# Attention and ternary FFN on eight cores: FFN groups moved between the heads, loads and stores reordered, thresholds inside attention, first compare on VectorE

### What is the reference?

```python
    def _L0_attn_ref(x, Wq, bq, Wk, bk, Wv, bv, Wo, bo):
        B, T, H = (2, 2048, 2048)
        NH = 16
        HS = H // NH
        ROPE_BASE = 10000.0

        def apply_rope(x):
            hs = x.shape[-1]
            t = jnp.arange(x.shape[2], dtype=jnp.float32)
            inv_freq = 1.0 / ROPE_BASE ** (jnp.arange(0, hs, 2, dtype=jnp.float32) / hs)
            ang = t[:, None] * inv_freq[None, :]
            cos, sin = (jnp.cos(ang), jnp.sin(ang))
            x1, x2 = (x[..., 0::2], x[..., 1::2])
            out_even = x1 * cos - x2 * sin
            out_odd = x1 * sin + x2 * cos
            return jnp.stack([out_even, out_odd], axis=-1).reshape(x.shape)
        Bsz, Tl, h = x.shape
        q = (x @ Wq + bq).reshape(Bsz, Tl, NH, HS).transpose(0, 2, 1, 3)
        k = (x @ Wk + bk).reshape(Bsz, Tl, NH, HS).transpose(0, 2, 1, 3)
        v = (x @ Wv + bv).reshape(Bsz, Tl, NH, HS).transpose(0, 2, 1, 3)
        q = apply_rope(q)
        k = apply_rope(k)
        scale = 1.0 / math.sqrt(HS)
        attn = jnp.einsum('bhqd,bhkd->bhqk', q, k) * scale
        attn = jax.nn.softmax(attn, axis=-1)
        tril = jnp.tril(jnp.ones((Tl, Tl), dtype=attn.dtype))
        attn = attn * tril[None, None, :, :]
        out = jnp.einsum('bhqk,bhkd->bhqd', attn, v)
        o = out.transpose(0, 2, 1, 3).reshape(Bsz, Tl, h)
        return o @ Wo + bo

    def _L0_ffn_ref(x, w_fc, w_proj):
        B, S, D, H = (8, 4096, 2048, 5120)

        def ternarize_weight(w):
            abs_mean = jnp.maximum(jnp.mean(jnp.abs(w)), 1e-05)
            thr = 0.7 * abs_mean
            one = jnp.ones((), dtype=w.dtype)
            q = jnp.where(w > thr, one, jnp.where(w < -thr, -one, jnp.zeros((), dtype=w.dtype)))
            return w + jax.lax.stop_gradient(q * abs_mean - w)
        h = jnp.einsum('bsd,hd->bsh', x, ternarize_weight(w_fc))
        h = jnp.square(jax.nn.relu(h))
        return jnp.einsum('bsh,dh->bsd', h, ternarize_weight(w_proj))

    x = L0_attn_x
    # --- layer 0 (prb) ---
    xn = _layernorm(x, axis=-1)
    x = x + _L0_attn_ref(xn, L0_attn_Wq, L0_attn_bq, L0_attn_Wk, L0_attn_bk, L0_attn_Wv, L0_attn_bv, L0_attn_Wo, L0_attn_bo) + _L0_ffn_ref(xn, L0_ffn_w_fc, L0_ffn_w_proj)
    return x
```

### What does the change do?

- `head_groups`, `windows`: the number of F groups in each window is changed. Heads 0 to 14 had 157 groups and have 138, the last head had 3 and has 18, the tail had none and has 4. A group T (the one matmul that sums the absolute sums over the partitions) joins window 1.
- First stage: the third tile of `x` is loaded ahead of the biases, and the second block of value weights waits for that tile; the first eight value groups come in another order (`v_item`); the small constants are loaded at tile 8.
- Key stage: weight loads are issued at other points, and the stores of the rotated keys move from SyncE's queue to GpSimd's. The keys of head 0 are loaded inside the key stage.
- Thresholds: the sums, the T matmul, the thresholds and the root are done in slots of the first windows of attention. The first scores wait for 8 rotated tiles and for single evacuations, where they waited for all of them and for the thresholds.
- The first compare of each FFN block moves from GpSimd to VectorE, two slots ahead of the second one.

```diff
@@ -105,6 +105,28 @@
 
 
 
+def v_item(gi):
+
+    if gi < 8:
+        return gi % 4, gi // 4
+    if gi < 64:
+        return gi // 2, gi % 2
+    return (gi - 64) % 32, 2 + (gi - 64)//32
+
+
+def v_pair(s):
+
+    if s < 4:
+        return s % 2, s // 2
+    if s < 32:
+        return s // 2, s % 2
+    return (s - 32) % 16, 2 + (s - 32)//16
+
+
+V_ITEMS = [v_item(gi) for gi in range(128)]
+V_STORES = [v_pair(s) for s in range(64)]
+
+
 def rope_item(r):
 
     if r < 2:
@@ -141,12 +163,12 @@
 
     if h < NH - 1:
         proj = ((0, 1), (2,), (3,), (4,), (5,), (6,), (7,), ())
-        ffn = (1, 1, 1, 2, 1, 2 if h % 2 else 1, 1, 2)
+        ffn = (0, 1, 1, 2, 1, 2 if h % 5 == 4 else 1, 1, 2)
         if h == 0:
-            ffn = (0, 0, 1, 2, 2, 2, 1, 2)
+            ffn = (0, 0, 1, 2, 1, 2, 1, 2)
     else:
         proj = ((),) * 8
-        ffn = (2, 2, 2, 2, 2, 2, 2, 2)
+        ffn = (2, 2, 2, 3, 2, 3, 2, 2)
     return proj, ffn
 
 
@@ -155,7 +177,7 @@
     out, f = [], 0
     for wdw in range(NWIN):
         h, k = wdw // 8, wdw % 8
-        groups = []
+        groups = [("T", 0, 1.0)] if wdw == 1 else []
         if h < NH:
             proj, ffn = head_groups(h)
             for m in proj[k]:
@@ -223,11 +245,11 @@
             if kind == "F" and idx % 4 == 0:
                 started[idx // 4] = 8*wdw
     for fb in range(NFB):
-        free = FINISH["F", 4*(fb - 2) + 3] + 1 if fb >= 2 else 0
-        a = max(free, started[fb] - 16, 0)
-        assert a + 4 <= started[fb], (fb, a, started[fb])
+        free = FINISH["F", 4*(fb - 2) + 3] + 1 if fb >= 2 else FINISH["T", 0] + 4
+        a = max(free, started[fb] - 12)
+        assert a + 3 <= started[fb], (fb, a, started[fb])
         first.setdefault(a, []).append(fb)
-        second.setdefault(a + 4, []).append(fb)
+        second.setdefault(a + 2, []).append(fb)
     return first, second
 
 
...
@@ -361,12 +383,14 @@
         def sync_first(sy):
             sy.dma_start(out=x_t[0][:], in_=d["xp"][0:128, :]).then_inc(sem["x0"], 16)
             sy.dma_start(out=x_t[1][:], in_=d["xp"][128:256, :]).then_inc(sem["x1"], 16)
+            sy.dma_start(out=x_t[2][:], in_=d["xp"][256:384, :]).then_inc(sem["x2"], 16)
             sy.dma_start(out=bvq[:], in_=d["bvb"][:, 0:1024]).then_inc(sem["bv"], 16)
-            sy.dma_start(out=bqc[:], in_=d["bqc"]).then_inc(sem["const"], 16)
-            sy.dma_start(out=bkc[:], in_=d["bkc"]).then_inc(sem["const"], 16)
-            sy.dma_start(out=mk2[:].rearrange("p s k -> p (s k)"), in_=d["mk2"]).then_inc(sem["const"], 16)
-            sy.dma_start(out=x_t[2][:], in_=d["xp"][256:384, :]).then_inc(sem["x2"], 16)
             for t in range(NTB):
+                if t == 8:
+                    sy.dma_start(out=bqc[:], in_=d["bqc"]).then_inc(sem["const"], 16)
+                    sy.dma_start(out=bkc[:], in_=d["bkc"]).then_inc(sem["const"], 16)
+                    sy.dma_start(out=mk2[:].rearrange("p s k -> p (s k)"),
+                                 in_=d["mk2"]).then_inc(sem["const"], 16)
                 sy.wait_ge(sem["xn"], t + 1)
                 side, i = (xown, t) if t < 16 else (xoth, t - 16)
                 sy.dma_start_transpose(out=side[:, :, i*128:(i+1)*128],
...
@@ -398,20 +421,8 @@
                         sy.wait_ge(sem[f"vst{b}"], v_final[b])
                     sy.dma_start(out=cos_w[:], in_=d["cos2"][:, 0:OWN]).then_inc(sem["cos_w"], 16)
                     sy.dma_start(out=sin_w[:], in_=d["sin2s"][:, 0:OWN]).then_inc(sem["cos_w"], 16)
-
-                r = (e - 64)//2 - 3
-                if e % 2 == 1 and 0 <= r < NROPE:
-                    kind, h, half = rope_item(r)
-                    if kind == "O":
-                        sy.wait_ge(sem["rope"], r + 1)
-                        sy.dma_start(out=k_scr[h, :, half*1024:(half+1)*1024],
-                                     in_=ke[r % 4][:]).then_inc(sem[f"kst{r % 4}"], 16)
-                        stored = r
-            for r in range(stored + 1, NROPE):
-                kind, h, half = rope_item(r)
-                sy.wait_ge(sem["rope"], r + 1)
-                sy.dma_start(out=k_scr[h, :, half*1024:(half+1)*1024],
-                             in_=ke[r % 4][:]).then_inc(sem[f"kst{r % 4}"], 16)
+                if e == 100:
+                    load_head(sy, 0)
 
         def load_head(sy, h):
             for half in range(2):
...
@@ -556,20 +566,15 @@
                             in_=d["wv"][q, :, c*2048:(c+1)*2048]).then_inc(sem[f"wv{q}{c}"], 16)
 
         def store_v(g, s):
-            if s < 32:
-                m, q = s // 2, s % 2
-            else:
-                m, q = (s - 32) % 16, 2 + (s - 32)//16
+            m, q = V_STORES[s]
             side, bb = m // 8, m % 8
-            if s < 32:
-                g.wait_ge(sem["vev"], 4*m + 3 + q)
-            else:
-                g.wait_ge(sem["vev"], 64 + 2*(s - 32) + 2)
+            g.wait_ge(sem["vev"], V_ITEMS.index((2*m + 1, q)) + 1)
             g.dma_start(out=v_scr[4*q:4*q+4, :, (4*bb + 2*side)*128:(4*bb + 2*side + 2)*128]
                         .rearrange("h p c -> p h c"), in_=vst[s % 4][:]).then_inc(sem[f"vst{s % 4}"], 16)
 
         def gpsimd_first(g):
             load_wv(g, 0)
+            g.wait_ge(sem["x2"], 16)
             load_wv(g, 1)
             for s in range(32):
                 if s == 28:
@@ -585,30 +590,30 @@
                 store_v(g, s)
             g.wait_ge(sem["vg"], 128)
             g.dma_start(out=wq_t[:], in_=d["wq"][0]).then_inc(sem["wq"], 16)
-            for r in range(NROPE):
-                g.wait_ge(sem["kev"], 2*(r + 1))
-                b = r % 4
-                g.dma_start(out=ksw[b][0:64, :], in_=ke[b][64:128, :]).then_inc(sem[f"sw{b}"], 16)
-                g.dma_start(out=ksw[b][64:128, :], in_=ke[b][0:64, :]).then_inc(sem[f"sw{b}"], 16)
-                kind, h, half = rope_item(r)
-                if kind == "O" and half == 1 and h + 2 < NH:
-                    if h == 0:
-                        g.wait_ge(sem["kqg"], 8)
-                    else:
-                        g.wait_ge(sem["kqg"], 2*r + 2)
-                    g.dma_start(out=wk_t[h % 2][:], in_=d["wk"][h + 2]).then_inc(sem[f"wk{h % 2}"], 16)
+            for r in range(NROPE + 3):
+
+                h = {4: 2, 6: 3}.get(r, (r - 2)//2)
+                if r in (4, 6) or (r >= 10 and r % 2 == 0 and h < NH):
+                    g.wait_ge(sem["kqg"], 2*r)
+                    g.dma_start(out=wk_t[h % 2][:], in_=d["wk"][h]).then_inc(sem[f"wk{h % 2}"], 16)
+                if r < NROPE:
+                    b = r % 4
+                    g.wait_ge(sem["kev"], 2*(r + 1))
+                    g.dma_start(out=ksw[b][0:64, :], in_=ke[b][64:128, :]).then_inc(sem[f"sw{b}"], 16)
+                    g.dma_start(out=ksw[b][64:128, :], in_=ke[b][0:64, :]).then_inc(sem[f"sw{b}"], 16)
+                if r >= 3 and rope_item(r - 3)[0] == "O":
+                    kind, h, half = rope_item(r - 3)
+                    g.wait_ge(sem["rope"], r - 2)
+                    g.dma_start(out=k_scr[h, :, half*1024:(half+1)*1024],
+                                in_=ke[(r - 3) % 4][:]).then_inc(sem[f"kst{(r - 3) % 4}"], 16)
 
         def gpsimd_second(g):
             g.wait_ge(sem["kqg"], 16)
             g.dma_start(out=wq_t[:], in_=d["wq"][1]).then_inc(sem["wq_b"], 16)
             g.wait_ge(sem["kqg"], NKQ - 4)
             g.dma_start(out=wk_t[0][:], in_=d["wk"][1]).then_inc(sem["wk_b"], 16)
-            g.wait_ge(sem["th"], 1)
-            for b in (2, 3):
-                g.wait_ge(sem[f"kst{b}"], kst_count(32 + b))
             proj = at_slot("P", 2)
             square = at_slot("F", 2)
-            tern_first, tern_second = tern_slots()
             for slot in range(8*NWIN + 8):
                 for m in proj.get(slot, ()):
                     hn, gi = m // 8 + 1, m % 8
@@ -630,12 +635,6 @@
                         g.wait_ge(sem[f"hst{f % 4}"], 16*(f//4))
                     g.tensor_tensor(h_t[f % 4][:], relu_t[f % 2][:], relu_t[f % 2][:],
                                     ALU.mult).then_inc(sem["sq"], 1)
-                for fb in tern_first.get(slot, ()):
-                    g.wait_ge(sem["fc"], 16*(fb + 1))
-                    if fb >= 2:
-                        g.wait_ge(sem["fg"], 4*(fb - 1))
-                    g.tensor_scalar(qfc[fb % 2][:], fcst[:], thr[:, 1:2], None,
-                                    ALU.is_lt).then_inc(sem["lt"], 1)
 
         def load_wo(g, q):
             if q == 0:
@@ -664,14 +663,9 @@
 
         def v_evac(v, gi):
 
-            if gi < 64:
-                t, q = gi // 2, gi % 2
-                s = 2*(t//2) + q
-                bcol = q*512
-            else:
-                t, q = (gi - 64) % 32, 2 + (gi - 64)//32
-                s = 32 + (gi - 64)//2
-                bcol = (q - 2)*512
+            t, q = V_ITEMS[gi]
+            s = V_STORES.index((t//2, q))
+            bcol = (q % 2)*512
             v.wait_ge(sem["vg"], gi + 1)
```

(73 more changed lines are left out.)

### What does the profiler show before the change?

How to read it: one execution, slowest core, us unless ns; L and a number is a source line. 1 busy time by engine, 2 the same in 40 slices (tenths; PEclk the granted TensorE clock), 3 DMA queues, 4 the chain that set the end, 5 groups by cost and what they waited for, 6 DMA issues and landing times.

```text
span 3644.7 us, 49039 instructions; the slowest of 8 cores (3596.1 to 3644.7 us)
## 1 busy us (share of the span) xinstructions
PE 3232.9 (89%) x15618; PEld 1517.7 (42%) x15618; DVE 2081.2 (57%) x3453; ACT 1539.1 (42%) x2764; POOL 677.4 (19%) x603
## 2 busy tenths in 40 slices
PE   5999999979998988999889899898952999997999
PEld 2444444434444444444444444444420444443444
DVE  3643444457788877888787787777864222322000
ACT  2432223336666666666666666666760000000000
POOL 0111111122222222223222222222100111001110
PEclk9999999989999999999999999999975999998999
DMA  9999999856777677666867676777557878768653
GB/s 228 275 220 273 271 258 276 246 144 132 157 149 150 132 147 155 141 145 140 166 128 150 144 148 136 150 147 148 107 95 208 247 251 251 246 223 258 230 183 143
DMA packets 835722, 673.90 MB, mean 185 GB/s; under 512 B 684048, under 2 KB 741520, under 8 KB 815888
## 3 DMA queue, kind: packets, MB, share of 16 engines
q1 hardware_dynamic: 809760, 587.38, 62.7%
q0 software_dynamic: 25712, 83.38, 11.2%
HBM read 447.82 MB, written 71.30 MB: 142 GB/s over the span
## 4 chain that ended last, share of the span: by engine, by line
PE 48%; DMA 20%; DVE 14%; issue 10%; ACT 5%; SPq 3%; DVEq 0%; POOL 0%; ACTq 0%; POOLq 0%
PE psum L1042 11%; PE psum L1124 8%; PE psum L1179 8%; DMA wst<-wpr 8%; PE psum L1093 7%; PE psum L1114 6%; DMA fca<-wfc 4%; PE psum L1184 3%; DVE negm L795 3%; PE psum L1141 3%; ACT psum L1005 2%; DMA pt_big<-p_big 2%; PE psum L1063 2%; DMA ksw<-ke 1%; SPq L468 1%
## 5 line engine op out<-in xcount | busy, mean ns | idle before, releaser
L1093 PE MATMUL psum<-krot,qrot 128*128 128x512 bf16 x2048 | 628.3, 389 | 78.4 <-ACT p_sml L1005 52.5
L1124 PE MATMUL psum<-xown,qfc 128*128 128x512 bf16 x2560 | 658.6, 385 | 37.9 <-DVE o_sb L909 24.3
L1179 PE MATMUL psum<-qpr,h_c 128*128 128x512 bf16 x2560 | 581.4, 386 | 102.8 <-DMA h_c<-hT_scr 57.9
L795 DVE TENSOR_REDUCE negm<-psum 128x1 f32<-128x1024 f32 x384 | 468.8, 1221 | 264.0 <-PE psum L1093 258.5
L1005 ACT ACTIVATE p_big<-psum,negm 128x1024 bf16<-128x1024 f32 x320 | 356.4, 1114 | 328.3 <-DVE negm L795 277.5
L1179 PEld LDWEIGHTS psum<-qpr,h_c 128*128 128x128 bf16 x2560 | 250.7, 99 | 424.0 <-issue 133.0
L1005 ACT ACTIVATE psum<-psum,mfin 128x1024 f32<-128x1024 f32 x384 | 416.4, 1084 | 6.4 <-PE psum L1093 5.0
L1124 PEld LDWEIGHTS psum<-xown,qfc 128*128 128x128 bf16 x2560 | 251.2, 99 | 359.4 <-issue 73.8
L631 POOL TENSOR_TENSOR h_t<-relu 128x512 bf16<-128x512 f32 x160 | 174.9, 1093 | 940.8 <-ACT relu L1022 940.8
L1093 PEld LDWEIGHTS psum<-krot,qrot 128*128 128x128 bf16 x2048 | 191.0, 99 | 290.8 <-issue 136.5
L885 DVE TENSOR_SCALAR qpr<-wst,thr 128x1024 bf16<-128x1024 f32 x80 | 60.6, 757 | 384.6 <-DMA wst<-wpr 384.4
(11 more groups left out here) (103 smaller groups left out, 3657.5 us busy)
## 6 DMA issues: line engine op xcount, KB each, us to landing
h_c<-hT_scr SPq DMA_DIRECT2D x32, 2560.0 KB, 13.5
fca<-wfc SPq DMA_DIRECT2D x80, 512.0 KB, 6.7
pra<-wpr SPq DMA_DIRECT2D x80, 512.0 KB, 7.1
fcst<-wfc SPq DMA_DIRECT2D x40, 1024.0 KB, 5.9
wst<-wpr SPq DMA_DIRECT2D x80, 512.0 KB, 7.7
x_t<-xp SPq DMA_DIRECT2D x32, 1024.0 KB, 6.4
o_c<-o_scr SPq DMA_DIRECT2D x32, 1024.0 KB, 15.0
ksw<-ke POOLq DMA_DIRECT2D x192, 128.0 KB, 4.3
```

Of the source, the lines that this page charges most:

```text
L795: v.tensor_reduce(negm[:, j, vv, t:t+1], src, axis=ax, op=ALU.max, negate=True).then_inc(sem["smax"], 1)
L1093: ins = t_.matmul(psum[:, c0+b2*512:c0+(b2+1)*512], qrot[h % 2][:, i*128:(i+1)*128], krot[h % 2][:, :, b*256:(b+1)*256], start=True, stop= ...
L1124: ins = t_.matmul(psum[:, bank:bank+512], qfc[fb % 2][:, cb*128:(cb+1)*128], xown[:, cb, tc*512:(tc+1)*512], start=(cb == 0), stop=(cb == ...
L1179: t_.matmul(psum[:, bank:bank+512], h_c[z % 2][:, fb, c0:c0+128], qpr[q % 2][:, fs, :], start=(fb == 0), stop=False)
```

### How fast was the old version?

| | |
|---|---|
| median of 3 runs | 3637.2 us (3631.76, 3637.2, 3807.81) |
| the profiled execution | 3646.21 us; span of its slowest core 3644.7 us |
| spans of the 8 cores | 3596.1 to 3644.7 us |
| TensorE (PE) busy | 3232.9 us, 89% of the span |
| VectorE (DVE) busy | 2081.2 us, 57% |
| ScalarE (ACT) busy | 1539.1 us, 42% |
| GpSimd (POOL) busy | 677.4 us, 19% |
| chain that ended last | PE 48%, DMA 20%, DVE 14%, issue 10%, ACT 5% |

### What did the forecast say?

TensorE was taken to set the pace through the heads. The terms, -66 + 13 + 7 - 15 - 8 - 4 + 8 = -65 us, took 3637 to 3572, taken as 3570 us, between 3535 and 3608.

### Did it help?

New time over old: 0.9928, so faster.

The changed kernel takes 3619.62 us, median of 9 runs (lowest 3601.36), against 3642.26 us, median of 9 (lowest 3631.76), for the kernel before. The ratio of the undisturbed runs is 0.9928, with a 95% interval of 0.9903 to 0.9953: 0.7% faster, 26 us, where some 65 us had been forecast.

The account below looks back on a forecast made before the run.

Parts of the forecast that it names:

- Key stage: Key stage: it waits 12.4 us for its weights; earlier weight loads give minus 8 us.
- Step into attention: Between key stage and attention: scores no longer wait for thresholds or first key load, only last rotated tiles; minus 15 us.
- Groups moved from the heads: Attention and tail: 157 groups become 138 in fifteen heads, minus 66 us; last head plus 13; tail plus 7.
- Compare on VectorE: Heads: 40 compares of about 1.5 us add 60 us to VectorE, which has slack; charged plus 8 us.
- The way to 3670 us: Heads and end: compares delay row maxima, all 60 us on path, moved groups cost 66 again; no separate chance given.
- Start: First stage: first value group waits 45.2 us for the first transposed tile; reordered first loads give minus 4 us.

### Why was the prediction wrong?

The forecast was 3570 us, some 65 us under the kernel before; the gain was 26 us. **The main cause is one reordered queue.** The change moved the stores of the rotated keys from SyncE to GpSimd and put each behind the swap of the tile three later. That swap waits for an evacuation by ScalarE, and the next evacuation waits for the store, so while the FFN weights are being loaded the stage turns at the pace of a store's landing: ScalarE's wait for stores went from 1.2 to 189.3 us, and the key stage of core 7, the slowest in both profiles, from 265.7 to 316.3 us. With only the store issued ahead of the swap, in the same queue, the stage takes 255.9 us and the kernel 3562 to 3566 us (ratio to the kernel before 0.9762, against 0.9928). With the stores alone moved in the kernel before, it became 69 us slower. With this one order mended the gain is 0.0238, 87 us, and so more than was forecast, above all because a second step failed the other way: the compare's move was charged 8 us and gave about 65. That was luck: had the compare cost the 8 us charged for it, the changed kernel would have been some 47 us slower than the one before (an estimate from these numbers).

Step by step:

- **Key stage, forecast minus 8 us, measured plus 50.6.** This is the step that failed. The forecast took the 12.4 us wait for weights as what the change would relieve, and put the moved stores at nothing: it didn't follow the ring of four buffers through them. The relief was real: in the run with the store ahead of the swap the stage is 10 us shorter than before and waits 5.2 us for weights. The ring buried it, and TensorE's wait for weights, loaded from the same queue, came to 54.1 us.
- **Step into attention, forecast minus 15 us, measured about plus 1.** Scores start 0.2 us after the last key matmul instead of 16.9: minus 16.7, as forecast. But the first background group then waits 20.5 us for its query weights, whose load stands behind the last stores in GpSimd's queue, and TensorE, in order, makes no further scores meanwhile: plus 17.6 to the first row sum. With the stores back in SyncE's queue that wait is 9.6 us.
- **Groups moved from the heads, forecast minus 66 + 13 + 7 = minus 46 us, measured minus 49** (putting the old counts back costs 0.0135 of 3640 us). The net is right, its terms are not. The heads gave 71 us on core 7 and 56 by the median of the eight cores, the tail took 13 and not 7. The last head took nothing and not 13: 94.3 us with 3 groups and with 18, as TensorE had only been busy 55 us of it, at a clock of 0.82 between waits, and now runs at 1.00.
- **Compare on VectorE, forecast plus 8 us, measured minus 65**, by taking it back in the changed kernel and, within the spread of the runs, by making this move alone in the kernel before (3588 us, where it takes 3653). The forecast added 60 us of compares to VectorE (they take 51, 1.28 us each) and looked for no cost of GpSimd's compare to VectorE. That cost was larger: VectorE's busy time fell from 2081.2 to 2043.7 us although 40 compares of 1.28 us were added. Operations that read two tensors from SBUF had been held when they began while GpSimd compared: one sum took 3.94 us where it takes 0.69. The way to 3670 us that it feared, all compares on the path and the moved groups paid for again at the end, didn't come about: the heads are 113.6 us shorter and the last head no longer.
- **Start, forecast minus 4 us, measured plus 4.9.** The first value matmul starts 1.6 us earlier, but two later value groups wait 5.5 us for transposed tiles. Why those come later wasn't tried.

The Trainium skill, SBUF — State Buffer, section "SBUF: two separate sides", states that VectorE and GpSimd share a pair of ports as an exclusive lock, that a VectorE operation with two SBUF inputs contends with a GpSimd operation that reads SBUF, and that whichever starts first has the pair for its whole instruction. The trace agrees on who is held: `krot<-ke,ksw` and `lf<-lsum,fac` have both inputs in SBUF and are held, row maxima read from PSUM inside the same compare take their usual 1.22 us; and a compare that begins while VectorE is at such a product is itself lengthened, from 5.43 to as much as 6.39 us. On how long, the measurement decides: the two-input operations were let go after 3.6 us of a compare of 5.43, as the last section shows. That the ports are the reason is the Trainium skill's word; the runs show the holding and its price.

On core 7 the sum closes: against the forecast the key stage and the query weights cost 75 us more, the start 9 and the tail 6 more; the heads gave 113.6 us where 66 less 8 had been forecast, 56 better, and the last head 13 better. That is 21 us worse than 65, which leaves the 44 us by which the two profiled spans differ. The other 18 us to the measured 26 lie in the choice of executions: the profiled one of the changed kernel took 3602.54 us, near the lowest of its nine, that of the kernel before 3646.21, above its median.

The single edits don't add up to the whole. The compare gave 65 us, the counts 49, the order of the stores cost 60: minus 54 us, where the whole is minus 26. On core 7 the heads became 74 us shorter by the compare alone and 71 by the counts, and only 113.6 together. Some of the rest shows in the heads: with the old counts and the compare on VectorE they take 1771 us on core 7 when nothing else is changed and 1802 in the changed kernel, and VectorE's wait for swapped keys is 27.5 us in the one and 81.3 in the other. The two differ in the spacing of the two compares, four slots and two, among other things; the cause stays open.

### What carries over to other kernels?

Before a DMA moves to another engine's queue, write down for each entry what it waits for and who waits for it, and look for a ring through the buffers: a store that frees a buffer must not stand behind an instruction that waits for a later user of that ring. Ask of an elementwise operation on GpSimd what it does to VectorE, by comparing the mean of VectorE's two-input operations inside and outside it; the busy time of the engine that takes it over may fall. A stage in which TensorE idles at a lowered clock can take in more matmuls than its idle time at that clock suggests: here 15 groups, 52 us of them at full clock, for nothing, in a head with 40 us of idle time.

### What did the runs show of the hardware that was not expected?

- **How long a compare on GpSimd holds VectorE depends on VectorE's operation.** In the kernel before, a compare begins at 1038.52 us and lasts 5.43 us; the operation on 128x8 elements that begins at 1038.67 us ends at 1042.24, 3.72 us after the compare's start, and takes 3.57 us instead of 0.16. Others of its kind that met a compare of 5.43 us end 3.72 or 3.73 us after its start too, wherever they began, and products of 0.69 us end 4.25 us after it: both are let go some 3.57 us after the start, and from then on two-input operations (0.17 and 0.69 us) run at their usual length while the compare's record goes on. But the scaling of probabilities, bf16 from SBUF to SBUF with one tensor input, is held nearly to the end: one that began 0.08 us after a compare took 5.46 us instead of 0.28, and one that began 4.64 us after another took 1.07 us instead of 0.48.

```profile
1038.52 5.43 POOL L637 TENSOR_SCALAR qfc<-fcst,thr 128x2048 bf16<-128x2048 f32 x1
...
1038.67 3.57 DVE L809 SCALAR_TENSOR_TENSOR lf<-lsum,fac 128x8 f32<-128x8 f32 x1 [1.03 <-ACT fac L1008]
...
1722.55 5.46 POOL L637 TENSOR_SCALAR qfc<-fcst,thr 128x2048 bf16<-128x2048 f32 x1
...
1722.63 5.46 DVE L837 TENSOR_SCALAR p_big<-p_big,gain 128x256 bf16<-128x256 bf16 x1
```

- **The holding goes both ways.** Ten of the 40 compares on core 7 of the kernel before last 5.85 to 6.39 us, the others 5.43 to 5.46. All ten, and none of the others, begin while VectorE is at a product with two SBUF inputs.
- **Lost time on VectorE hides in small operations.** In the kernel before, `lf<-lsum,fac` took 443 ns on average instead of 161 over 114 windows, 32 us in all, and `krot<-ke,ksw` 1814 ns instead of 692, another 32 us. Neither stands among the costliest groups.
- **Not the queue, but what waits for the landing, made the store dear.** The 256 KB key stores took much the same from either queue, as the DMA table shows for the kernel before and the changed one (count, KB each, median us from issue to landing), and 8.0 us in the kernel with the order mended, whose key stage is the shortest of the three on core 7. Inside the ring each microsecond of landing counts: at 5 to 9 us a store the turns took 9 to 12 us, at 2.6 to 3.8 us a store they kept TensorE's 6.9.

```profile
k_scr<-ke SPq DMA_DIRECT2D x32, 256.0 KB, 6.2
```

```profile
k_scr<-ke POOLq DMA_DIRECT2D x32, 256.0 KB, 6.5
```
